# GpSimd instead of VectorE subtracts the rounded gate and up weights in an attention and mixture-of-experts kernel

**Profiler page.** How to read it: one execution, slowest core, us unless ns; L and a number is a source line. 1 busy time by engine, 2 the same in 40 slices (tenths; PEclk the granted TensorE clock), 3 DMA queues, 4 the chain that set the end, 5 groups by cost and what they waited for, 6 DMA issues and landing times.

```text
span 328.0 us, 7893 instructions
## 1 busy us (share of the span) xinstructions
PE 307.5 (94%) x2017; PEld 255.3 (78%) x2018; DVE 207.7 (63%) x751; ACT 158.7 (48%) x321; POOL 152.7 (47%) x178
## 2 busy tenths in 40 slices
PE   2999799999999998799999989999999999999996
PEld 1667677787788777688887878888888888888885
DVE  5557789668575774747945545655555565555885
ACT  1695587477645646333333444444444444442321
POOL 6100307386746667274700455665656566671000
PEclk9999999999999999899999999999999999999999
DMA  7912132101101011011311222223232223104992
GB/s 209 327 35 66 46 115 68 34 33 36 57 19 57 26 41 51 17 46 50 103 35 41 73 67 81 76 79 96 66 90 81 77 83 83 47 27 127 297 281 66
DMA packets 36789, 27.14 MB, mean 83 GB/s; under 512 B 4370, under 2 KB 33428, under 8 KB 36768
## 3 DMA queue, kind: packets, MB, share of 16 engines
q1 hardware_dynamic: 32416, 18.40, 21.0%
q0 software_dynamic: 4352, 8.47, 7.6%
HBM read 15.23 MB, written 12.14 MB: 83 GB/s over the span
## 4 chain that ended last, share of the span: by engine, by line
PE 84%; DVE 6%; DMA 3%; ACT 3%; issue 3%; POOL 1%; SPq 1%; DVEq 0%
PE ps L911 11%; PE ps L913 9%; PE ps L912 9%; PE ps L1136 9%; PE ps L1060 9%; PE ps L975 8%; PE ps L948 7%; PE ps L962 4%; PE ps L1124 4%; PE ps L1103 3%; PE ps L930 2%; PE ps L996 2%; ACT prob L432 2%; PE ps L934 2%; DMA smalls<-small 1%
## 5 line engine op out<-in xcount | busy, mean ns | idle before, releaser
L388 POOL DMA_INDIRECT ybuf<-yrow,yid x72 | 70.8, 984 | 62.7 <-DVE yrow L837 50.8
L367 POOL DMA_INDIRECT xbuf<-xrow,pos x64 | 63.1, 985 | 23.4 <-issue 18.0
L826 DVE TENSOR_TENSOR ehid<-esil,ps 128x512 f32<-128x512 f32 x36 | 24.7, 687 | 36.2 <-ACT esil L539 36.2
L539 ACT ACTIVATE esil<-ps 128x512 f32<-128x512 f32 x36 | 21.5, 597 | 43.2 <-PE ps L913 43.2
L506 ACT ACTIVATE sil<-ps 128x512 f32<-128x512 f32 x32 | 19.1, 599 | 47.4 <-PE ps L913 47.3
L975 PE MATMUL ps<-v_sb,pT 128*128 128x129 f32 x288 | 37.9, 277 | 0.7 <-DVE x_all L612 0.4
L1136 PE MATMUL ps<-w_dn,ehT 128*128 x284 | 37.6, 275 | 0.0
L948 PE MATMUL ps<-xT,yT 128*128 128x512 f32 (+3 forms) x96 | 37.3, 498 | 0.0
L975 PEld LDWEIGHTS ps<-v_sb,pT 128*128 128x128 f32 x288 | 34.8, 192 | 1.9 <-issue 1.3
L432 ACT ACTIVATE prob<-ps,nmax 128x128 f32<-128x128 f32 (+7 forms) x32 | 23.7, 742 | 24.9 <-DVE nmax L601 24.8
L374 POOL TENSOR_TENSOR rstd<-veps,mhalf 128x4 f32<-128x4 f32 (+1 forms) x8 | 11.2, 1394 | 51.6 <-DVE veps L628 51.6
(11 more groups left out here) (140 smaller groups left out, 593.6 us busy)
## 6 DMA issues: line engine op xcount, KB each, us to landing
xg<-xbuf SPq DMA_DIRECT2D x72, 65.0 KB, 1.8
raw<-wall SPq DMA_DIRECT2D x10, 256.0 KB, 2.7
xrow<-ybuf SPq DMA_DIRECT2D x8, 256.0 KB, 5.4
out<-x_all SPq DMA_DIRECT2D x7, 256.0 KB, 3.8
x_all<-x SPq DMA_DIRECT2D x3, 512.0 KB, 7.1
w_dn<-wall SPq DMA_DIRECT2D x1, 1280.0 KB, 8.3
ybuf<-yrow,yid POOLq DMA_INDIRECT x72, 2.3
xbuf<-padrow SPq DMA_DIRECT2D x16, 65.0 KB, 1.7
```

The source lines that it names most:

```text
L367: pl.indirect_dma_start(out=xbuf, out_offset=bass.IndirectOffsetOnAxis(ap=pos[:, g, n:n + 1], axis=0), in_=xrow[k][b % 2][:, tile, :], in_ ...
L388: pl.indirect_dma_start(out=ybuf, out_offset=bass.IndirectOffsetOnAxis(ap=yid[par][:, k:k + 1], axis=0), in_=yrow[par][:, k, :], in_offset ...
L826: ve.tensor_tensor(slots(ehid[par][:]), slots(esil[par][:]), halves(pair_banks(par), 1), ALU.mult).then_inc(S["emul"], 1)
```

**Starting point.**

| | before |
|---|---|
| median of 3 runs | 328.38 us (327.43 to 329.0) |
| the profiled execution, its time | 329.71 us |
| its span in the profile | 328.0 us |
| TensorE busy | 307.5 us (94%) |
| VectorE busy | 207.7 us (63%) |
| ScalarE busy | 158.7 us (48%) |
| GpSimd busy | 152.7 us (47%) |
| chain that ended last | PE 84%, DVE 6%, DMA 3%, ACT 3%, issue 3%, POOL 1% |

**Reference program.**

```python
# x: 4 x 1024 x 128 float32; 8 experts, top 2, 2 shared experts, hidden size 256
x = x + attention(layernorm(x), Wk, Wq, Wv)       # causal, softmax(Q K^T / sqrt(128)) V
h = layernorm(x).reshape(-1, 128)
def ffn(h, w1, w2, w3):
    return silu(h @ w1.T) * (h @ w3.T) @ w2.T
shared = ffn(h, sw1[0], sw2[0], sw3[0]) + ffn(h, sw1[1], sw2[1], sw3[1])
rw, sel = top_k(h @ router_w.T + expert_bias, 2)
rw = softmax(rw)
combine = einsum('tk,tke->te', rw, one_hot(sel, 8))
out = sum over e of combine[:, e, None] * ffn(h, w1[e], w2[e], w3[e])
return x + out + shared
```

**Patch.**

`weight_rest` goes from VectorE's program to GpSimd's, with the same operands and semaphores. GpSimd makes rests 0 to 4 before its first root of the second layer norm, 5 to 8 between the first and the second root, and rest 9 after the second root, before the first group of sends. VectorE's program loses its ten.

```diff
@@ GpSimd's program
+            def weight_rest(n):
+                after(pl, "whi", n)
+                pl.tensor_tensor(w_parts[:, n, :, 1, :], raw[n % RAWS][:], w_parts[:, n, :, 0, :].bitcast(F32),
+                                 ALU.subtract).then_inc(S["wlo"], 1)
+
@@ GpSimd's program, after root(g) is defined
+            for n in range(5):
+                weight_rest(n)
             root(0)
+            for n in range(5, NX - 1):
+                weight_rest(n)
             for g in range(1, NG):
                 root(g)
+                if g == 1:
+                    weight_rest(NX - 1)
                 send(g - 1)
             send(NG - 1)
@@ VectorE's program
-            def weight_rest(n):
-                after(ve, "whi", n)
-                ve.tensor_tensor(w_parts[:, n, :, 1, :], raw[n % RAWS][:], w_parts[:, n, :, 0, :].bitcast(F32),
-                                 ALU.subtract).then_inc(S["wlo"], 1)
-
@@ VectorE's loop over the 32 steps of attention
                 if n == 6:
                     bias_split()
-                if 2 <= n <= NX + 1:
-                    weight_rest(n - 2)
                 if n == NA - 1:
                     x2_rest(0)
```

**After the run.** Slower: a run takes 1.5% more time than it did.

| | before | after |
|---|---|---|
| median | 328.38 us (327.43 to 329.0) | 333.54 us (331.04 to 334.11, 4 runs) |
| ratio | 1 | 1.0153, 95% interval 1.0107 to 1.0198 |
| the profiled execution, its time and span | 329.71 us, 328.0 us | 333.17 us, 331.4 us |
| VectorE, GpSimd busy | 207.7, 152.7 us | 204.4, 164.5 us |

A forecast was written before the change was run, and what follows sets the result against it. No engine is full from about 20 to 56 us; a chain of waits through all engines bounds the kernel. The later second root nets 0.9 us more, with 1.2 us saved already included: 329.2 us, range 327.8 to 331.2.

The forecast's parts named there:

- GpSimd's second root stands in line behind the ninth weight subtraction: GpSimd's second root must follow the ninth subtraction and ScalarE's ninth rounding; probability-times-V matmuls begin about 53.1 us, not 52.17: net 0.9 us more.
- VectorE's relief takes 1.2 us off the chain ahead of the ninth rounding: VectorE's ten subtractions hold 4.8% of the chain from 30 to 55 us; the rounding ends at about 49.1, not 50.30.
- GpSimd's subtraction takes 1.16 us: A 128x512 subtraction on GpSimd costs four times its 0.29 us select over 128x128; VectorE's 0.68 us is the lower bound.
- the root then ends at 51.3 us: GpSimd's second root and wait end at 49.1 + 1.16 + 1.0 = 51.3 us, where VectorE began to normalise at 50.02.
- VectorE's work behind the root takes as long as before: From the start of normalising to the residual sum's end stays 1.73 us; the sum ends at about 53.0 instead of 51.75.
- VectorE's own traffic: In the strongest way to a slower kernel, each GpSimd subtraction takes 2 us or more beside VectorE's memory traffic.
- TensorE only starts later: The probability-times-V matmuls wait for the residual sum and begin at about 53.1 us instead of 52.17; no other TensorE loss priced.
- the first root stays on time and the third has room: GpSimd's first root should stay on time; the third had 4.52 us of idle ahead, which later sends just about use up.
- Its strongest way to a slower kernel: Subtractions of 2 us or more make GpSimd's first and third roots late, each holding up VectorE: 331.5 us; slower overall 0.25.

**Why the prediction was wrong: two terms missing and one that did not hold.**

The prediction was 329.2 us, no change within 0.5%; measured were 333.54 us against 328.38, a ratio of 1.0153 (1.0107 to 1.0198). The main cause is the one it named: GpSimd's second root stands in line behind the ninth weight subtraction, which itself waits for ScalarE's ninth rounding. With this root alone put ahead of the ninth and tenth subtractions (rests 8 and 9), and all else as in the changed kernel, the kernel took 328.48 us, 1.0007 (0.9983 to 1.0031) of the kernel before. The prediction forecast for this line, with the gains taken off, 0.9 us, and the traces show 4.6 us more between the first root and the third. It took 1.2 us of relief for granted that were not there, and it put at nothing two things that the late root brings: a longer normalisation and a slower TensorE. Point by point:

- **That VectorE's relief takes 1.2 us off the chain ahead of the ninth rounding: wrong, by about 1.0 us.** The rounding ended at 50.27 us where it had ended at 50.30; counted from the first root's start it came 0.19 us sooner. The share of the chain that two subtractions of 0.60 us had was no more than an upper bound here. The first saved one and a first root shorter by 0.37 us (2.27 us instead of 2.64, with no VectorE subtraction beside it) were eaten up by the first normalisation, which took 2.12 us instead of 1.12 with the sixth subtraction beside it; and the row maximum after the second saved one then waited 0.29 us for TensorE's scores. With GpSimd's subtractions made to wait until each normalisation was done, and the second root early, the normalisations took 1.12 us, the same rounding came 0.68 us sooner than in the kernel before, and the kernel took 326.57 us against 328.13. That is what the relief was worth there, with one small VectorE instruction still held for 0.5 us.
- **That GpSimd's subtraction takes 1.16 us: nearly right.** It took 1.27 us at the median of ten. The Trainium skill's "GPSIMD Engine Reference", section 3.1, gave 4.50 us for 2048 columns, from which 1.12 us was an estimate; the trace's 1.27 us for 512 columns decides.
- **That the root then ends at 51.3 us: the line was right, the time was not.** 50.27 + 1.27 + 1.02 us gives 52.6, and the root ended at 52.60. With the root left late but the tenth subtraction moved behind the sends, so that nothing ran beside the second normalisation, the third root came 1.99 us later than before and the kernel took 331.39 us: that is the price of the order, net of what VectorE's relief gave and the first held normalisation took.
- **That VectorE's work behind the root takes as long as before: wrong, 1.06 us.** The normalisation took 2.17 us in the changed kernel, with the tenth subtraction beside it, and 1.11 us with that one moved behind the sends. One of its four instructions was held for about the length of GpSimd's subtraction:

  The kernel after, VectorE's normalising instructions from 30 to 60 us (duration ns, min/median/max):

```profile
L647 DVE TENSOR_SCALAR xrow<-x_all,mv,rstd x8: 335/342/1397, 35.6 to 54.5; 128x128 f32<-128x128 f32 x8
```

  The same lines of the kernel before:

```profile
L636 DVE TENSOR_SCALAR xrow<-x_all,mv,rstd x8: 331/340/505, 35.8 to 50.8; 128x128 f32<-128x128 f32 x8
```

  The median is the same, 0.34 us, and the longest went from 0.51 to 1.40 us. The prediction spoke of "VectorE's own traffic" only as something that slows GpSimd; it was GpSimd that held VectorE, and GpSimd's subtractions took 1.26 to 1.28 us in the changed kernel, whatever was beside them. The Trainium skill's "SBUF — State Buffer", section "Who interferes with whom", says that GpSimd's SBUF ports are VectorE's second pair, that a `tensor_scalar` can, with suitable operands, enter a mode that contends for that pair, and that a VectorE instruction with two SBUF inputs contends with a GpSimd instruction that reads SBUF. The traces agree on both kinds: 1.40 us for a `tensor_scalar` of 0.34, and, when two GpSimd subtractions in a row ran beside it, 3.13 us for a two-input difference of 0.15.
- **That TensorE only starts later: wrong, 1.52 us.** Its idle time ahead of the late matmuls was 3.25 us, and behind it its granted clock was 0.56 of full for 3.6 us, that is mostly 1.2 GHz; the 16 matmuls took 3.53 us instead of 2.04. With three unused matmuls in the gap they started 22.09 us behind the first root instead of 22.10, took 2.02 us, and the kernel took 331.21 us. With an idle time of 2.20 us, in the kernel whose tenth subtraction was moved behind the sends, the clock did not fall in the execution that was profiled. Of the changed kernel's four executions the only one with a mean clock of 1.0 (TensorE's granted clock over the whole execution, as a share of full) took 331.04 us, the others, with 0.99, 333.17 to 334.11.
- **That the first root stays on time and the third has room: right.** The first started 0.44 us after the rest ahead of it had ended, and the third had 5.38 us of idle time ahead of it; its delay is that of the chain.

The sum over the stretch: 1.99 (late root, with what the relief gave) + 1.06 (held normalisation) + 1.52 (clock) = 4.57 us, which is how much later the third root came after the first. The last two arise only behind the late root. With the root early, the second normalisation was held all the same, 2.07 us, but the matmuls started only 0.06 us later than in the kernel before, behind 0.24 us of idle time, and took 2.02 us.

The medians differ by 5.2 us. Executions with the same mean clock fit the sum: at 1.0 the changed kernel's one took 331.04 us and the kernel before's 16, timed with the experiments, 327.69 at the median, 3.35 us less, where the first two terms make 3.05. The third term is not paid in every execution, and the clock can also fall at another place, about 140 us: it did so in the profiled executions of both kernels. In the changed kernel's, with a mean of 0.99, it fell at both places. What is left, some tenths of a microsecond, was not traced.

The range of the prediction ended at 331.2 us. Its strongest way to a slower kernel, at 331.5, had slow subtractions of 2 us or more for a cause, with the first and the third root late by them, and that was not what happened.

**What to carry to other kernels.**

Before moving work to an engine that "has time", list what stands behind it in that engine's program and what it waits for itself: here a 1.3 us subtraction that had to wait for another engine sat ahead of a 1 us root on which three engines waited, and a change of two lines in the order made the difference between 1.5% slower and no loss. Then look at which instructions of VectorE will run beside the moved one: with the root ahead of the ninth subtraction, keeping GpSimd's subtractions clear of the two normalisations gave 326.57 us against 328.13 of the kernel before, where the root's place alone gave 328.48 against 328.09. What an instruction held of the chain of waits was here more than its removal gave: 1.2 us on the chain, 0.2 and at best 0.7 us gained.

**What was not expected of the hardware.**

- A GpSimd subtraction of two SBUF operands held one of VectorE's normalising instructions for about all of its own time, 1.40 us instead of 0.34, while the subtraction itself kept to 1.26 to 1.28 us in the changed kernel. In the kernel with the second root ahead of it, a subtraction took 1.35 us, with the normalisation under way when it began. Where two GpSimd subtractions followed each other, a VectorE difference of two SBUF operands waited for both, 3.13 us instead of 0.15. Not all of VectorE's instructions were held: beside one and the same subtraction a residual sum with an input in PSUM took its usual 0.35 us, and a small product of two SBUF inputs 0.66 instead of 0.15. The other way round, GpSimd's first root took 2.64 us in the kernel before, with a VectorE subtraction beside it, and 2.27 in the changed kernel, without one.
- 3.25 us of idle TensorE in the middle of a busy stretch was followed by 3.6 us at mostly half clock (0.56 of full), which cost 1.52 us. In the same profile the clock fell once more, behind 2.24 us of idle time at 140.8 us. Behind the same idle time it fell in the profiled execution of the kernel before (0.67 from 136 to 140 us) and did not in that of the kernel with the second root ahead of the ninth subtraction (1.00 from 125 to 145 us), so the same gap does not cost the same in each execution.
